# Pooled rows on GpSimd and ScalarE, and context steps shared otherwise between two slots, in a recurrent convolution with attention over layers

## The edit

The product of the attention weights and the pooled rows, with its scaling and its sum, was one VectorE instruction. Now GpSimd multiplies, and ScalarE scales by the inverse of the weights' sum and accumulates. On ScalarE this stands ahead of the ReLU of the slot, on GpSimd ahead of the gated low part (in the first 23 slots behind `joint_end`). The shares of a task's steps between slots n+2 and n+3 (`t.head`) were filled up to 7.3 us of estimated VectorE work; now they begin at half and are moved one by one until the estimated work of the two slots is level. At least two steps stay in the banks, where there are two.

```diff
-SLOT_US = 7.3
+ATTEND_US = 0.52
 def give_heads():
     busy = [0] * (SLOTS + 8)
+    blending = [t for t in TASKS if t.blends]
     for t in TASKS:
-        busy[t.n - 1] += 0.9 if t.direct else 0.0
-        busy[t.n - (1 if t.late else 2)] += 1.0
-        busy[t.n + 1] += 0.6
+        busy[t.n + 1] += 0.57
+        busy[t.n - 1] += 0.91 if t.direct else 0.0
+        busy[t.n - (1 if t.late else 2)] += 1.1
         if t.layer:
-            busy[t.n + (4 if t.leads else 2)] += 0.75 + (STEP_US * t.layer if t.leads else 0)
-    for t in TASKS:
-        if t.blends:
-            t.head = max(min(2, t.layer), min(t.layer, int((SLOT_US - busy[t.n + 2]) / STEP_US)))
-            busy[t.n + 2] += STEP_US * t.head
-            busy[t.n + 3] += STEP_US * (t.layer - t.head)
+            busy[t.n + (4 if t.leads else 2)] += ATTEND_US + (STEP_US * t.layer if t.leads else 0)
+    for t in blending:
+        t.head = max(fewest(t), t.layer // 2)          # fewest(t) = min(2, t.layer)
+        busy[t.n + 2] += STEP_US * t.head
+        busy[t.n + 3] += STEP_US * (t.layer - t.head)
+    moved = True
+    while moved:
+        moved = False
+        for t in blending:
+            for d in (-1, 1):
+                more = STEP_US * d
+                if fewest(t) <= t.head + d <= t.layer and (busy[t.n + 2] - busy[t.n + 3] + more) * more < -1e-6:
+                    t.head += d
+                    busy[t.n + 2] += more
+                    busy[t.n + 3] -= more
+                    moved = True
...
             def exponentials(t):
                 act.wait_ge(max_ready, t.attending + 1)
+                some(act, pooled_formed, sum(u.layer < L - 1 for u in ATTENDING[:max(0, t.attending - 1)]))
...
+            def sum_pooled(t):                          # ScalarE
+                l, b = t.layer, t.attending % 2
+                act.wait_ge(pooled_formed, t.pooled)
+                act.wait_ge(link, t.links + 1)
+                nc.scalar.activation(pooled_terms[:, b, 0:l + 1], pooled_terms[:, b, 0:l + 1], ACT.Copy,
+                                     scale=inv_sum[:, b, :], accum_out=state[:, t.image, 1, l:l + 1]).then_inc(
+                    pooled_ready, 1)
...
+                if lead4 and pools(lead4):
+                    sum_pooled(lead4)
+                if behind and pools(behind):
+                    sum_pooled(behind)
                 if prev is not None:
                     relu(prev)
...
                 nc.vector.scalar_tensor_tensor(factors[:, b, 0:l], weights[:, b, 0:l], inv_sum[:, b, :],
                                                state[:, t.image, 2, 0:l], ALU.mult, ALU.mult).then_inc(link, 1)
-                if l == L - 1:
-                    return
-                nc.vector.scalar_tensor_tensor(pooled_terms[:, b, 0:l + 1], weights[:, b, 0:l + 1], inv_sum[:, b, :],
-                                               state[:, t.image, 1, 0:l + 1], ALU.mult, ALU.mult,
-                                               accum_out=state[:, t.image, 1, l:l + 1]).then_inc(pooled_ready, 1)
...
+            def form_pooled(t):                         # GpSimd
+                l, b = t.layer, t.attending % 2
+                some(pool, pooled_ready, t.pooled - 2)
+                pool.wait_ge(exp_ready, t.attending + 1)
+                pool.wait_ge(query_ready, t.number + 1)
+                if t.leads:
+                    pool.wait_ge(upd_done, l)
+                else:
+                    pool.wait_ge(joint_done, t.quad.index + 1)
+                nc.gpsimd.tensor_tensor(pooled_terms[:, b, 0:l + 1], weights[:, b, 0:l + 1],
+                                        state[:, t.image, 1, 0:l + 1], ALU.mult).then_inc(pooled_formed, 1)
```

More of the change, by code:

```diff
@@ L145, in give_rows, with fewest @@
             free.append((gone + 2, t.row, (t,)))
+def fewest(t):
+    return min(2, t.layer)
 def give_heads():
     busy = [0] * (SLOTS + 8)
+    blending = [t for t in TASKS if t.blends]
     for t in TASKS:
-        busy[t.n - 1] += 0.9 if t.direct else 0.0
-        busy[t.n - (1 if t.late else 2)] += 1.0
-        busy[t.n + 1] += 0.6
+        busy[t.n + 1] += 0.57
+        busy[t.n - 1] += 0.91 if t.direct else 0.0
+        busy[t.n - (1 if t.late else 2)] += 1.1
         if t.layer:
-            busy[t.n + (4 if t.leads else 2)] += 0.75 + (STEP_US * t.layer if t.leads else 0)
-    for t in TASKS:
-        if t.blends:
-            t.head = max(min(2, t.layer), min(t.layer, int((SLOT_US - busy[t.n + 2]) / STEP_US)))
-            busy[t.n + 2] += STEP_US * t.head
-            busy[t.n + 3] += STEP_US * (t.layer - t.head)
+            busy[t.n + (4 if t.leads else 2)] += ATTEND_US + (STEP_US * t.layer if t.leads else 0)
[14 more added lines that the diff above has]
+                    moved = True
 def give_pairs():
@@ L336, in conv_seq_kernel @@
         link = sem("link")
+        pooled_formed = sem("pooled_formed")
         pooled_ready = sem("pooled_ready")
@@ L444, in follower, with pools @@
             return t if t is not None and not t.leads else None
+        def pools(t):
+            return 0 < t.layer < L - 1
         def round_in(slot):
@@ L913, in step @@
                 lead, lead3, behind = leader(slot, 2), leader(slot, 3), follower(slot, 2)
+                lead4 = leader(slot, 4)
                 updates = lead3 is not None and lead3.layer > 0
@@ L1230, in step @@
                 quad, lead, lead3 = QUADS.get(slot), leader(slot, 2), leader(slot, 3)
+                lead4, behind = leader(slot, 4), follower(slot, 2)
+                if lead4 and pools(lead4):
+                    form_pooled(lead4)
                 cur, near = AT.get(slot), AT.get(slot + 1)
@@ L1247, in step @@
                 follows = near is not None and not near.late
+                if behind and pools(behind) and slot > SCRATCH_FREE:
+                    form_pooled(behind)
                 if follows:
@@ L1252, in step @@
                     joint_end(quad)
+                if behind and pools(behind) and slot <= SCRATCH_FREE:
+                    form_pooled(behind)
                 if follows:
```

## What the kernel has to compute

```python
for idx in range(8):                                   # x: 32 images, 128 channels, 28 x 28
    x = relu(conv3x3(x, conv_w[idx]) + conv_b[idx])
    seq = x.mean((-2, -1))
    nh, nc = _dsu(seq, ht[0], ct[0], p); ht, ct = nh[None], nc[None]
    if idx != 0:
        hx, cx = ht[-1][0], ct[-1][0]                  # the state of image 0
        kh, _ = _dsu(k, hx, cx, p); k = k * kh
        pooled = v.mean((-2, -1))
        vh, _ = _dsu(pooled, hx, cx, p); v = v * vh[..., None, None]
    x, k, v = _attention(x, k, v)                      # w = softmax(q.k); x += sum_t w[t] * v[t]
return x
```

## Where the time went without the edit

| what | value |
|---|---|
| time, median of 3 (lowest, highest) | 2048.18 us (2046.95, 2051.11) |
| the profiled execution's own time, its span | 2054.97 us, 2053.2 us |
| granted TensorE clock, mean over the span | 0.973 |
| PE busy | 1923.1 us, 94% |
| DVE busy | 1708.1 us, 83% |
| ACT busy | 1175.1 us, 57% |
| POOL busy | 987.6 us, 48% |
| chain of waits, by engine | PE 71%, DVE 23%, issue 3%, ACT 2% |

### Its profile

How to read it: one execution, slowest core, us unless ns; L and a number is a source line. 1 busy time by engine, 2 the same in 40 slices (tenths; PEclk the granted TensorE clock), 3 DMA queues, 4 the chain that set the end, 5 groups by cost and what they waited for, 6 DMA issues and landing times.

```text
span 2053.2 us, 33489 instructions
## 1 busy us (share of the span) xinstructions
PE 1923.1 (94%) x9947; PEld 1656.1 (81%) x9947; DVE 1708.1 (83%) x3155; ACT 1175.1 (57%) x3523; POOL 987.6 (48%) x1554
## 2 busy tenths in 40 slices
PE   7998987889999999999999999999999999999985
PEld 6787776768888878888888888888888888887864
DVE  5566677797787888888888888988888887898998
ACT  4565554455656555656566666666665666665552
POOL 3343543444455545444545555455545554555442
PEclk9999998899999999999999999999999999999998
DMA  6543332344444444444444444444444454444332
GB/s 190 154 140 101 94 89 65 84 110 126 114 125 109 126 111 112 122 126 114 123 118 125 125 126 127 132 125 123 119 119 126 124 134 117 111 115 112 97 97 67
DMA packets 86436, 239.81 MB, mean 117 GB/s; under 512 B 10410, under 2 KB 43252, under 8 KB 86260
## 3 DMA queue, kind: packets, MB, share of 16 engines
q1 hardware_dynamic: 49396, 186.28, 28.5%
q0 software_dynamic: 36864, 51.40, 15.0%
HBM read 168.70 MB, written 17.56 MB: 91 GB/s over the span
## 4 chain that ended last, share of the span: by engine, by line
PE 71%; DVE 23%; issue 3%; ACT 2%; POOL 1%; DMA 1%; DVEq 0%; ACTq 0%; SPq 0%; POOLq 0%
PE banks L573 67%; DVE hist_all L1072 13%; DVE banks L1072 2%; DVE end_terms L1032 2%; DVE banks L1005 2%; PE banks L679 1%; PE banks L624 1%; DVE mid_terms L1025 1%; DVE mid_terms L1026 1%; DVE factors L1055 1%; PE banks L667 1%; DMA x_in<-in_x 1%; POOL mid_lo L1204 0%; DVE pooled_terms L1059 0%; PE banks L651 0%
## 5 line engine op out<-in xcount | busy, mean ns | idle before, releaser
L1204 POOL TENSOR_TENSOR mid_lo<-mid_terms,mid_hi 128x392 fp32r<-128x392 f32 x512 | 541.3, 1073 | 382.8 <-DVE factors L1055 269.0
L573 PE MATMUL banks<-mid_hi,w_hi 128*128 128x378 f32 (+1 forms) x1536 | 555.6, 362 | 61.3 <-DVE hist_all L1072 47.6
L573 PE MATMUL banks<-end_terms,end_weight 128*128 128x378 f32 (+1 forms) x1536 | 562.2, 503 | 23.6 <-DVE banks L1005 23.6
L573 PE MATMUL banks<-mid_lo,w_hi 128*128 128x378 f32 (+1 forms) x1536 | 523.0, 340 | 0.0
L573 PE MATMUL banks<-mid_hi,w_lo 128*128 128x378 f32 (+1 forms) x1536 | 522.5, 340 | 0.0
L1226 POOL DMA_DIRECT2D end_lo<-end_terms x256 | 227.8, 890 | 588.8 <-ACT end_lo L879 577.7
L1072 DVE SCALAR_TENSOR_TENSOR hist_all<-hist_all,factors 128x784 f32<-128x784 f32 x429 | 459.4, 1071 | 5.6
L573 PEld LDWEIGHTS banks<-end_terms,end_weight 128*128 128x128 f32 x1536 | 291.2, 196 | 169.6 <-issue 39.0
L897 ACT ACTIVATE banks<-banks,conv_bias 128x784 f32<-128x784 f32 x217 | 192.5, 887 | 369.8 <-PE banks L573 369.5
L573 PE MATMUL banks<-end_hi,end_weight 128*128 128x378 f32 (+1 forms) x1536 | 387.7, 388 | 0.0
L573 PEld LDWEIGHTS banks<-mid_hi,w_hi 128*128 128x128 f32 x1536 | 293.9, 191 | 79.9 <-DVE hist_all L1072 61.9
(11 more groups left out here) (97 smaller groups left out, 2040.4 us busy)
## 6 DMA issues: line engine op xcount, KB each, us to landing
end_weight<-end_weights SPq DMA_DIRECT2D x256, 576.0 KB, 3.7
end_lo<-end_terms POOLq DMA_DIRECT2D x256, 196.0 KB, 3.0
x_in<-in_x SPq DMA_DIRECT2D x32, 392.0 KB, 3.6
out<-hist_all SPq DMA_DIRECT2D x32, 392.0 KB, 5.0
hist_all<-in_L_conv_conv_w SPq DMA_DIRECT2D x8, 576.0 KB, 4.6
end_weights<-hist_all SPq DMA_DIRECT2D x8, 576.0 KB, 3.1
hist_all<-in_L_conv_ih_w SPq DMA_DIRECT2D x1, 48.0 KB
hist_all<-in_L_conv_hh_w SPq DMA_DIRECT2D x1, 48.0 KB
```

Of the source, the lines that this page charges most:

```text
L573: mm = nc.tensor.matmul(bank[:, o0 * HALF:o1 * HALF], w[:, (3 * m if m < 2 else 0) + row, :], (terms if m == 3 else terms[:, m % 2])[:, (o ...
L1204: nc.gpsimd.tensor_tensor(mid_lo[t.n % 2][:, m, :], mid_terms[t.n % 2][:, m, :], mid_hi[t.n % 2][:, m, :].bitcast(f32), ALU.subtract).then ...
```

## A guess before measuring

The prediction took TensorE to bound the kernel, with VectorE mattering only in slots where its load is larger. Its terms, 3 us for the pooled product plus 15 for the shares less 2, gave 16 us: 2032 us, range 2012 to 2056.

## Timing with the edit

The edit hardly moved the run time (-0.44%).

| what | before | after |
|---|---|---|
| median of 14 runs each | 2050.84 us (2046.95 to 2055.63) | 2041.07 us (2037.96 to 2045.56) |
| ratio, 95% interval | | 0.9956 [0.9946, 0.9966] |
| profiled execution: time, span | 2054.97, 2053.2 us | 2039.57, 2037.8 us |
| granted TensorE clock, mean | 0.973 | 0.972 |

The kernel is 0.44% faster, 9.8 us. The profiled execution of before was itself 4 us above its median, so the two traces differ by 15 us; where it matters I go by ratios. A run of the kernel before that took 2271.43 us at a mean granted clock of 0.783, beside the first four experiments, is left out of their ratios.

What follows compares the result with a forecast made beforehand.

Steps and rivals of the forecast that it cites:

- That TensorE bounds the kernel and VectorE matters only in its full slots: Mid-run, TensorE takes 6.86 us a task without a stop; VectorE matters only where its load exceeds that, as 8.15 us.
- The levelled shares at 15 us: Fullest VectorE slots lose about one 1.04 us step; half a microsecond in 30 of 62 TensorE waits gains 15 us.
- The pooled product off VectorE at 3 us of gain: On VectorE's 23% of the chain, 0.14 us for each of 192 products: 6 us at most, 3 us taken.
- The step that failed: GpSimd's product fits its wait for the factors, ScalarE's sum the 2.1 us ahead of the ReLU; 2 us off for lateness.
- a net gain of 1 us: Moved pooled row: 3 us gained on VectorE, less 2 us for the ReLU waiting for a late reciprocal.
- The strongest way to the other side: ReLU held behind the reciprocal delays edges and rounding: 0.9 us in 50 full slots, less 18 us gained, 2075 us.

Runs made afterwards that it cites:

- the first four experiments: New shares alone on the kernel before, 0.9927; pooled row alone, 1.0114; the kernel after with ScalarE's sum behind the ReLU everywhere, 0.9975, or in the first 23 slots, 0.9941.

## Afterwards

### Why the prediction missed

The forecast was 2032 us, a gain of 16 us; the kernel took 2041.07 us against 2050.84 us, a gain of 9.8 us. The direction was right and the time inside the range of 2012 to 2056 us, but the gain was sized 1.6 times too large (1.8 times by the ratio, 0.44% where 0.79% was forecast).

**The main cause of the measured outcome.** Sharing the context steps evenly between two slots gains about 15 us, and moving the pooled row to GpSimd and ScalarE gives about 6 us of it back. With the new shares alone the kernel took 2029.46 us against 2045.35 us (0.9927), and TensorE's idle time fell from 130.1 to 109.4 us; with both changes it took 0.9956 of the kernel before, and TensorE was idle 116.1 us. With the pooled row moved alone the kernel took 2068.18 us against 2045.35 us (1.0114).

**That TensorE bounds the kernel and VectorE matters only in its full slots** was right. TensorE's waits on the context steps fell from 47.6 to 31.0 us, and a full slot that took VectorE 8.15 us took 7.01 us. Its waits on the seeding (the subtraction that writes a task's second bank) fell too, from 23.6 to 13.2 us, but not by the shares: with them alone they stayed at 23.5 us. They fell to 14.4 us when ScalarE's ReLU was made to wait for the reciprocal, and TensorE then waited 11.3 instead of 2.9 us for the row that ScalarE writes behind the ReLU.

**The levelled shares at 15 us** (half a microsecond in 30 of TensorE's 62 waits) were sized right in the total: 15.9 us alone. The waits did not shrink in that pattern: those on the context steps fell from 47.6 us in 51 waits to 34.1 us in 36, and those on the seeding did not fall.

**The pooled product off VectorE at 3 us of gain.** The sum had priced it at the 0.14 us that the chain showed. That was too much: the product ran while the first context step waited for the factors anyway, and that step now starts 0.259 us behind the factors instead of 0.282 us. The two rows of the product read 59.5 us busy; VectorE's time shrank by 192 x 0.023 = 4.4 us by these medians and by 7.1 us in its busy time, with no gain in the kernel's. The Trainium skill says on its page Perfetto Trace Analysis, section Optimizing Scalar/DVE Operations, that offloading from a saturated VectorE to ScalarE or GpSimd "may make sense", and that between GpSimd and VectorE it "might not help"; here the rows show how little it freed.

**The step that failed** is the one that said GpSimd's small product fits into its wait for the factors and ScalarE's sum into the 2.1 us ahead of the ReLU, with 2 us taken off. Both waits were read in the middle of the run, and there no more than 2.6 us was lost over 98 tasks. In the first 23 slots the product stands on GpSimd behind the joint update, and the sum ahead of the ReLU carries that lateness onto the path of the ReLU: between 98 and 260 us ScalarE waited 22.1 us in 9 waits for products of 0.19 to 0.54 us. In one slot the ReLU started 4.44 us behind the exponentials; with the sum put behind the ReLU it was 1.71 us. By the 25th task the kernel was 7.5 us behind the one with the shares alone; from the 9th to the 25th TensorE was idle 21.7 us instead of 14.6 us, with the same 132.5 us busy. With the sum put behind the ReLU in those slots only, the idle time there was 15.4 us and the kernel took 2031.76 us (0.9941, an interval that still overlaps that of 0.9956); with the old shares the same edit took the time from 2068.18 to 2059.87 us (1.0114 to 1.0066). Instead of a net gain of 1 us the moved row cost about 6 us.

**The strongest way to the other side** named the right place, the ReLU held behind a new wait, and the wrong partner. It had the reciprocal of VectorE as what holds it. With that wait alone added to the new shares, the pooled product left on VectorE, the kernel took 2031.59 us (0.9922) against 2029.46 us (0.9927): 2.1 us by the medians, 1.8 us of TensorE's idle time and 3.7 us of the span, where the prediction had priced the held ReLU at 45 us.

**What stays open.** The two parts are not additive: 0.9927 x 1.0114 is 1.0040, and the kernel after measured 0.9956. With the old shares the moved row costs 23 us, with the new ones 6 us. Much of the difference is TensorE's granted clock, which the prediction did not weigh. With the old shares and the moved row the mean clock was 0.967 to 0.970 in all eight runs, with the ReLU held in the first 23 slots and without; the kernel before had 0.973 to 0.978 beside them. The medians lie 0.0065 apart, which over 2050 us is 13 us, an estimate that takes TensorE as busy throughout. The traces agree: with the pooled row moved alone TensorE was idle 132.6 us instead of 130.1 us and busy 1933.2 us instead of 1923.1 us with the same 9947 matmuls. The largest part lies between the 25th and the 51st task, where the granted clock was 0.88 instead of 0.91 and the busy time 222.8 us instead of 215.7 us. With the ReLU no longer held in the first 23 slots, 14 us of cost are left (2059.87 us against 2045.72 us), about what the clock accounts for. With the new shares the clock in that stretch was 0.91 without and 0.90 with the moved row. Why it stays low longer with the old shares and the moved row no run shows: TensorE's idle time there is 38.7 us, less than the 42.0 us of the kernel before.

With the new shares and the ReLU not held in the first 23 slots the kernel took 0.9941 of the kernel before, with the shares alone 0.9927: GpSimd's own time, the wait for the reciprocal and the longer path of the pooled row together cost about 3 us by these ratios (their intervals overlap) and 0.5 us by the spans. In the regular stretch, the 98 tasks from the 113th to the 211th, the moved row cost 2.6 us (705.7 instead of 703.1 us). The granted clock was 1.00 in both and TensorE's idle time 2.3 and 1.9 us, so most of it is busy time, 703.4 against 701.3 us for the same 3721 matmuls; its cause was not looked for.

### What to carry to other kernels

Two changes in one diff are priced one by one: here one gained 15 us and the other lost 6 us, and the sum hid both. A small instruction moved to other engines costs where it stands in their order, not by its length: find for each stage of the kernel what is ahead of it on the new engine, and put no wait for it ahead of an instruction on the main path. And where two instructions follow each other without a step between, the busy rows of the one in the shadow don't tell what its removal frees; take the interval between its neighbours with it and without it. Before a difference between two traces is put down to a wait, split it into TensorE's idle time and its busy time: here 10.1 of the 12.6 us that the moved row added to the old shares were the same matmuls at a lower granted clock.

### What the runs showed of the hardware

VectorE hid a 0.23 us instruction and its 0.08 us accumulator read almost whole between the factors and the step that reads them: from the start of the factors to that step it is 0.282 us with both and 0.259 us with nothing between them. On ScalarE the same sum took 0.29 us and 0.19 us for its accumulator, and on GpSimd a product of at most seven columns took 0.43 us on average (0.19 to 1.25 us, median 0.52 us), as the groups of after show:

```profile
L1263 POOL TENSOR_TENSOR pooled_terms<-weights,state 128x5 f32<-128x5 f32 (+5 forms) x192 | 82.9, 432 | 59.6 <-ACT weights L864 40.0 <-issue 18.5
...
L878 ACT ACTIVATE pooled_terms<-pooled_terms,inv_sum 128x5 f32<-128x5 f32 (+5 forms) x192 | 56.7, 295 | 116.2 <-DVE inv_sum L1089 87.6 <-POOL pooled_terms L1263 27.9 <-DVE factors L1091 0.8
...
L878 ACT ACTIVATION_READ_ACCUMULATOR pooled_terms<-pooled_terms,inv_sum 128x1 f32 x192 | 36.1, 188 | 0.0
```

So 59.5 us of rows on VectorE became 175.7 us (82.9 + 56.7 + 36.1) on two others.

A TensorE matmul of 128x378 took 0.33 us at a granted clock of 1.00 (2.4 GHz) and 0.52 us at 0.50 (1.2 GHz). With the pooled row moved and the old shares the mean granted clock over the whole run was 0.967 to 0.970 in all eight runs, against 0.973 to 0.978 for the kernel before.
